# Fetching the first group of messages at the end of the previous stage, and the node rows behind the second group

**Profiler page.** The page is one execution under the profiler, slowest core; times in us unless marked ns, Lnnn a source line. Parts: engine busy times, 40 slices in busy tenths (PEclk is TensorE's granted clock), DMA queues, the critical chain, the costliest instruction groups (busy, mean ns, idle before and its releaser), DMA issues. The chain is left out here.

```text
span 3814.3 us, 61883 instructions
## 1 busy us (share of the span) xinstructions
PE 3444.2 (90%) x17745; PEld 2359.3 (62%) x17781; DVE 2574.1 (67%) x4004; ACT 2047.9 (54%) x3863; POOL 1786.3 (47%) x1886
## 2 busy tenths in 40 slices
PE   3999849999969999699999999988799998999984
PEld 2776624445658888577777777755457774467752
DVE  6998728777869999689999999842314444134446
ACT  3887625555546666466666666610127760057731
POOL 5777765455517777489999899600000000000001
PEclk9999979999989999899999999999999999999997
DMA  6333231121347777755555555444001000000000
GB/s 163 72 59 58 37 80 48 35 59 42 106 163 215 220 214 218 187 158 158 159 160 160 158 158 157 112 167 131 0 21 55 21 8 1 22 29 21 21 1 27
DMA packets 366500, 370.29 MB, mean 97 GB/s; under 512 B 191542, under 2 KB 306610, under 8 KB 365723
## 3 DMA queue, kind: packets, MB, share of 16 engines
q1 hardware_dynamic: 297674, 202.58, 18.4%
q0 software_dynamic: 58048, 159.12, 15.4%
q10 hardware_dynamic: 10640, 6.80, 0.6%
HBM read 306.25 MB, written 61.77 MB: 96 GB/s over the span
## 5 line engine op out<-in xcount | busy, mean ns | idle before, releaser
L1965 PEld LDWEIGHTS psum<-message,scaled 128*128 128x128 f32 x1992 | 378.6, 190 | 194.0 <-issue 159.6
L1965 PE MATMUL psum<-message,scaled 128*128 128x256 f32 x1992 | 484.3, 379 | 0.0
L313 PE MATMUL psum<-other_hot,attr_parts 125*96 125x512 f32 (+1 forms) x1920 | 388.9, 363 | 69.1 <-DVE other_hot L411 68.5
L1927 POOL TENSOR_SCALAR mhot<-lane,rec_m 128x128 bf16<-128x128 f16 x332 | 443.2, 1335 | 11.9
L290 POOL DMA_INDIRECT records<-stage,index x320 | 381.5, 1192 | 131.6 <-issue 130.3
L1997 ACT ACTIVATE scaled<-mhot,rec_m 128x128 f32<-128x128 bf16 x1328 | 419.8, 390 | 2.4 <-POOL mhot L1927 2.4
L313 PEld LDWEIGHTS psum<-other_hot,attr_parts 125*96 125x96 f32 x1920 | 287.4, 165 | 170.3 <-issue 59.0
L1917 POOL DMA_INDIRECT xsrc<-xs_d,rec_m x332 | 340.8, 1026 | 98.1 <-issue 56.1
L1628 POOL DMA_INDIRECT source<-p_d,rec_h x332 | 318.3, 959 | 114.2 <-issue 103.2
L1986 ACT ACTIVATE left<-psum 128x512 f32<-128x512 f32 x332 | 198.2, 597 | 305.8 <-PE psum L1949 305.8
L2446 DVE CUSTOM_DVE_ANT_0 s<-psum,near_by 128x1280 f32<-128x1280 f32 x160 | 232.2, 1489 | 187.0 <-PE psum L2350 177.0
(11 more groups left out here) (292 smaller groups left out, 6636.7 us busy)
## 6 DMA issues: line engine op xcount, KB each, us to landing
stack<-stack_d SPq DMA_DIRECT2D x332, 128.0 KB, 3.6
stack_d<-parts SPq DMA_DIRECT2D x166, 128.0 KB
features<-in_edge_attr SPq DMA_DIRECT2D x20, 750.0 KB
near_by<-by_target_d SPq DMA_DIRECT2D x20, 640.0 KB, 4.1
w<-in_L_gnn_W SPq DMA_DIRECT2D x24, 512.0 KB, 4.2
records<-blank ACTq DMA_DIRECT2D x1, 6640.0 KB, 34.4
record<-records SPq DMA_DIRECT2D x83, 80.0 KB
rec_h<-records SPq DMA_DIRECT2D x83, 80.0 KB
```

Source lines behind the costliest of these rows:

```text
L313: mm = nc.tensor.matmul(ps_sums[:, c0:c0 + cw], parts[n.two][:, j, f], hot[f % HOTS][:, c0:c0 + cw], start=n.fixed and n.g == 0 and f == 0 ...
L1927: nc.gpsimd.tensor_scalar(hot[n.two][:, t], k.lane[:], record[n.slot][:, t, C_KEY:C_KEY + 1], None, ALU.is_equal).then_inc(hot_ready, 1)
L1965: last = nc.tensor.matmul(by_kind[:, 0:2 + m:1 + m], scaled[t][:, 1 + m], message[t][:, 4 + m:8:3 - m], start=False, stop=t % 2 == 1 and m ...
```

**Starting point.**

| what | before |
|---|---|
| median of 3 runs | 3819.52 us |
| the profiled execution's own time | 3816.1 us |
| its span | 3814.3 us |
| VectorE's last work of the first edge stage | starts at 1580.57 us |
| VectorE's first work of the message stage | starts at 1607.32 us |
| TensorE busy, 1580 to 1590 / 1620 to 1660 us | 0.00 of 10 / 40.00 of 40 us |

**Task.**

```python
    w = ssp(edge_attr @ W_f1) @ W_f2 * (ssp(s0 @ W_s1) @ W_s2)
    w1, w2, w3, w4 = jnp.split(w, 4, axis=-1)
    x0e, x1e = split_irreps(x[edge_src])
    sh0, sh1 = (edge_sh[:, 0], edge_sh[:, 1:4])
    out0 = w1 * x0e * sh0[:, None] + w4 * (jnp.einsum('eum,em->eu', x1e, sh1) / jnp.sqrt(3.0))
    out1 = w2[:, :, None] * x0e[:, :, None] * sh1[:, None, :] + w3[:, :, None] * x1e * sh0[:, None, None]
    edge_feat = merge_irreps(out0, out1)
    out = jax.ops.segment_sum(edge_feat, edge_dst, num_segments=old_x.shape[0])
    out = out + self_x
```

**Patch.** The first group's buffers for records, source rows and stack are allocated ahead of `edge_hidden`, together with the semaphores. Behind the last store of `edge_hidden`, the sync engine issues the load of the first group's records, waits for the stores of slot 0 and issues the four loads of its stack; GpSimd waits for the records and issues the four gathers of the source rows. In `edge_messages` the first group is not fetched again. The second group's load comes first there, behind the wait for all stores, then the own rows, then the third group. VectorE waits for the own rows ahead of its first addition and no longer ahead of its first message.

```diff
@@ -1611,6 +1611,12 @@
 
                 over_groups(sp, step, 3, 3)
 
+                sp.wait_ge(rec_in[0], earlier[0] + 16 * groups_in(0))
+                sp.dma_start(k.first_record[:].rearrange("p (h t) c -> p h t c", h=2), in_tiles(k.records[0:GROUP, :])
+                             ).then_inc(rec_in[0], 16)
+                sp.wait_ge(stored[0], 32 * groups_in(0))
+                fetch_stack(k, sp, Turn(0, 0, SLOTS, GROUPS), [k.first_stack], k.stack_in)
+
             @block.gpsimd
             def _(pool):
                 nc.gpsimd.memset(half[:], 0.5).then_inc(halved, 1)
@@ -1631,6 +1637,12 @@
                         ).then_inc(source_in[n.slot], 16)
 
                 over_groups(pool, gather, 0, 0)
+                pool.wait_ge(rec_in[0], earlier[0] + 16 * groups_in(0) + 16)
+                for t in range(SUB):
+                    nc.gpsimd.indirect_dma_start(
+                        k.first_source[:, t, :], None, k.xs_d[:, :],
+                        bass.IndirectOffsetOnAxis(ap=k.first_record[:, t, C_OTHER:C_OTHER + 1].bitcast(I32), axis=0)
+                    ).then_inc(k.message_source_in[0], 16)
 
             @block.tensor
             def _(pe):
@@ -1840,6 +1852,14 @@
                 over_groups(dve, step, 1, 2)
 
 
+def fetch_stack(k, sp, n, stack, stack_in):
+
+    for blk in range(4):
+        sp.dma_start(stack[n.slot][32 * blk:32 * blk + 32].rearrange("r h s c -> r (h s) c"),
+                     k.stack_d[bass.ds(n.g * 256 + blk % 2 * 128, 128), :]
+                     .rearrange("(b r) c -> r b c", r=32)).then_inc(stack_in[n.slot], 16)
+
+
 def edge_messages(k, summed_x):
 
 
@@ -1848,10 +1868,11 @@
         def sb(name, shape, dt=F32):
             return ctx.enter_context(nc.sbuf_tensor(name, shape, dt))
 
-        record = [sb(f"rec_m{b}", [P, SUB, REC]) for b in range(SLOTS)]
-        source = [sb(f"xsrc{b}", [P, SUB, D]) for b in range(SLOTS)]
-
-        stack = [sb(f"stack{b}", [P, 2, 2, GROUP // 2]) for b in range(SLOTS)]
+
+        record = [k.first_record] + [sb(f"rec_m{b}", [P, SUB, REC]) for b in range(1, SLOTS)]
+        source = [k.first_source] + [sb(f"xsrc{b}", [P, SUB, D]) for b in range(1, SLOTS)]
+
+        stack = [k.first_stack] + [sb(f"stack{b}", [P, 2, 2, GROUP // 2]) for b in range(1, SLOTS)]
         hot = [sb(f"mhot{b}", [P, SUB, P], BF16) for b in range(2)]
         scaled = [sb(f"scaled{t}", [P, 4, P]) for t in range(SUB)]
         left = [sb(f"left{b}", [P, 4, P]) for b in range(2)]
@@ -1861,8 +1882,7 @@
         message = [sb(f"message{t}", [P, 8, P]) for t in range(SUB)]
 
         rec_in, earlier = k.rec_in, [2 * 16 * groups_in(b) for b in range(SLOTS)]
-        stack_in = [k.sem(f"m_stack_in{b}") for b in range(SLOTS)]
-        source_in = [k.sem(f"m_source_in{b}") for b in range(SLOTS)]
+        stack_in, source_in = k.stack_in, k.message_source_in
         own_in, hot_ready, weights_in, left_out = k.sem("m_own_in"), k.sem("m_hot"), k.sem("m_weights"), k.sem("m_left")
         message_ready, sent, scaled_ready = k.sem("m_ready"), k.sem("m_sent"), k.sem("m_scaled")
         outer_done, added = k.sem("m_outer"), k.sem("m_added")
@@ -1879,13 +1899,16 @@
         with nc.Block() as block:
             @block.sync
             def _(sp):
-                for b in range(SLOTS):
-                    sp.wait_ge(k.stored[b], groups_in(b) * 32)
-
                 def fetch(near):
                     n = near(2)
-                    if not n.exists():
+                    if not n.exists() or n.fixed and n.g == 0:
                         return
+                    if n.fixed and n.g == 1:
+                        for b in range(SLOTS):
+                            sp.wait_ge(k.stored[b], groups_in(b) * 32)
+                    if n.fixed and n.g == 2:
+                        sp.dma_start(summed_x[:].rearrange("p (t c) -> p t c", c=D),
+                                     k.xs_d.rearrange("(t p) c -> p t c", p=P)).then_inc(own_in, 16)
                     if n.reaches(SLOTS):
 
                         sp.wait_ge(sent, (n.g - SLOTS + 1) * SUB)
@@ -1893,14 +1916,8 @@
                         sp.wait_ge(source_in[n.slot], 64 * n.round)
                     sp.dma_start(record[n.slot][:].rearrange("p (h t) c -> p h t c", h=2),
                                  in_tiles(k.records[bass.ds(n.g * GROUP, GROUP), :])).then_inc(rec_in[n.slot], 16)
-                    for blk in range(4):
-                        sp.dma_start(stack[n.slot][32 * blk:32 * blk + 32].rearrange("r h s c -> r (h s) c"),
-                                     k.stack_d[bass.ds(n.g * 256 + blk % 2 * 128, 128), :]
-                                     .rearrange("(b r) c -> r b c", r=32)).then_inc(stack_in[n.slot], 16)
-
-
-                sp.dma_start(summed_x[:].rearrange("p (t c) -> p t c", c=D),
-                             k.xs_d.rearrange("(t p) c -> p t c", p=P)).then_inc(own_in, 16)
+                    fetch_stack(k, sp, n, stack, stack_in)
+
                 over_groups(sp, fetch, 2, 0)
 
             @block.gpsimd
@@ -1929,7 +1946,7 @@
 
                 def step(near):
                     for t in range(SUB):
-                        if near(2).exists():
+                        if near(2).exists() and not (near(2).fixed and near(2).g == 0):
                             gather(near(2), t)
                         if near(1).exists():
                             one_hot(near(1), t)
@@ -2010,7 +2027,6 @@
             @block.vector
             def _(dve):
                 v = nc.vector
-                dve.wait_ge(own_in, 16)
 
                 def tile(n, t):
                     e = n.g * SUB + t
@@ -2033,6 +2049,8 @@
 
                 def add(n, half):
                     dve.wait_ge(sent, n.g * SUB + 2 * half + 2)
+                    if not n.reaches(1) and half == 0:
+                        dve.wait_ge(own_in, 16)
                     if n.reaches(1) or half == 1:
 
                         dve.wait_ge(added, 2 * n.g + half)
@@ -2598,6 +2616,11 @@
         k.values = k.room[:, 0:TILES * D].rearrange("p (t d) -> p t d", t=TILES)
         with ExitStack() as tensor_layer:
             tensor_nodes(k, tensor_layer)
+            k.first_record, k.first_source, k.first_stack = (
+                tensor_layer.enter_context(nc.sbuf_tensor(n, [P] + shape, F32)) for n, shape in (
+                    ("rec_m0", [SUB, REC]), ("xsrc0", [SUB, D]), ("stack0", [2, 2, GROUP // 2])))
+            k.stack_in = [k.sem(f"m_stack_in{b}") for b in range(SLOTS)]
+            k.message_source_in = [k.sem(f"m_source_in{b}") for b in range(SLOTS)]
             edge_hidden(k)
             summed_x = tensor_layer.enter_context(nc.sbuf_tensor("summed_x", [P, TILES * D], F32))
             edge_messages(k, summed_x)
```

**Effect.** Run time stayed within half a per cent, down by 0.27%.

The kernel with the change takes 3808.26 us in the median (3804.29 to 3810.51), before it took 3819.52 us. The ratio is 0.9973 with a 95% interval of 0.9963 to 0.9983, which is a gain of about 10 us (6 to 14 us): small, but clear of the measurement's uncertainty. The two medians lie 11.3 us apart, since the ratio goes by the fast runs alone; one execution of the kernel before took 11705 us and is not one of them. The span of the profiled execution fell from 3814.3 to 3806.1 us.

What follows compares the result with a forecast made beforehand. The prediction took the load chain at the seam, then a full TensorE, as the bound. Of 14 us at the first message, 10 stay at the second group, less 2 or 3: 3819.5 - 8 = 3811.5 us, between 3804 and 3819.

Steps and rivals of the forecast that it cites:

- 8 us of gain forecast: Whole kernel: the time falls from 3819.5 to 3811.5 us, a gain of about 8 us.
- The chain at the seam: End of first edge stage: own rows need 10.8 us, first record queues behind, GpSimd gathers only from 1595.28, VectorE idles 26.33 us.
- The early gathers end near 1590: End of first edge stage: four gathers at about 1.2 us each; engines meet afterwards, first message 14 us earlier than 1607.32.
- The third group's record is late behind the own rows: Message stage: record lands near 1607, second group's first summing matmul comes near 1613 instead of 1622.65, leaving 10 us.
- the sentence on the other side: Message stage: engines meet 7 us later, own rows compete with gathers, late third record stalls TensorE; 3822 us, no separate chance.
- The third group's source rows land near 1619 or 1620: Message stage, third group: gathered source rows arrive then, which may take back 2 or 3 us more of the gain.
- A start earlier by some us brings the end forward by as much: Message stage from 1620 on: TensorE is busy 40.00 of 40 us at full clock, so an earlier start carries through fully.

**Why the prediction was right where it was, and where it was off.**

The main cause of the gain is the order of the loads in the sync engine's queue. Before, the 2560 KB of the nodes' own rows stood ahead of the first group's record; GpSimd had that record 11.5 us after its issue, the four gathers of source rows came behind it, and VectorE's first message started 26.8 us after its last work of the edge stage. With the order alone changed and nothing fetched ahead, the record was there after 2.8 us, the first message came at 17.0 us, and the kernel took 3806.62 us against 3816.56 us before (ratio 0.9972), as much as the whole change gains in its own comparison (0.9973). With the early fetch alone (the first group loaded at the end of the stage before, the own rows still ahead of all other loads of the message stage) it took 3816.14 us (ratio 1.0003).

**The time: 8 us of gain forecast, about 10 us measured.** Right, with 3808.26 us inside 3804 to 3819. That it came so close is in part luck: the steps below show misses that cancel, and the seam itself gave 6.6 us up to the 21st addition into `summed_x`; the rest came from places that the forecast did not speak of.

**The chain at the seam: own rows, then the record, then the gathers, then the first message.** Right, and shown by the two halves run apart.

**The early gathers end near 1590, only then can the engines meet, and the first message starts near 1593 or 1594, 14 us earlier.** The first message came at 1594.29, 13.0 us earlier, of which 0.6 us is an earlier end of the edge stage in this trace. The gathers ended sooner than said and the meeting came later: the last early gather's issue ended at 1588.36, the next stage's first work on the sync engine and TensorE was at 1592.4, 4.0 us behind it. With these gathers put back into the message stage, its first issue came 8.3 us sooner after the edge stage's end, and the kernel took 3802.31 us (ratio 0.9966). The forecast counted what the early gathers win at the first message but did not ask how the order alone would do. It does as well: of the change's two halves only the order shows a gain.

**The third group's record is late behind the own rows, which leaves 10 us at the second group.** Right in mechanism; the size was off by some 2 to 4 us. The own rows took 14.4 us to land instead of the 10.8 us carried over. GpSimd had the third record at 1610.77 (forecast 1607), the second group's one-hot came at 1611.81 (1609), its first summing matmul at 1614.61 (1613) instead of 1622.65: 8.0 us were left and not 10. What goes with the longer landing is gathers on their way at the same time: 9.9 us at the start of the edge stage and 10.8 and 11.5 us at the seam with no gathers beside it, 14.4 us beside one group's, 17.2 and 17.4 us beside two groups'. The Trainium skill, "DMA: Bandwidth & Descriptors", section "Issuing engines are not separate DMA queues", says that DMAs of the sync engine and of GpSimd end on the same 16 DMA engines and interleave. The traces agree in the other direction too: the second group's last gather was issued by 1602.64 and its data were there at 1610.63, 8.0 us later, where with the own rows moved out of this stretch it took 3.9 us.

**The second group's source rows.** The sum did not have this term; only the sentence on the other side named the competition of own rows and gathers, and put its worst case at TensorE standing for all that was won. VectorE stood 7.47 us for these rows and TensorE 3.24 us. But the wait for the rows and GpSimd's wait for the third record ended within 0.2 us of each other (1610.63 and 1610.77), so the rows are not the cause alone: the second group's one-hots were ready for scaling only at 1613.28, and by that row the summing matmul at 1614.61 could have come about 1 us sooner at most, had the source rows been there in time (an estimate). With the own rows out of this stretch both waits shrank together (3.38 us and none), and the 21st addition came 5.1 us earlier (130.4 against 135.5 us), so the own rows cost that much even at their new place.

**The third group's source rows land near 1619 or 1620 and take back 2 or 3 us more.** They came later, at 1622.06, but took back less: TensorE stood 0.54 us for them, and the third group's first summing matmul was at 1626.10 instead of 1633.11, 7.0 us earlier, so 1.0 us was taken back. So the forecast left 2 us too much at the second group and took 1 to 2 us too much away at the third; the two misses nearly cancel, and its 8 us stand beside 7.0 us, or 6.4 us counted from the edge stage's end.

**"A start earlier by some us brings the end forward by as much. Nothing else changes."** Right within 2 to 3 us. To the 21st addition the gain is 6.6 us, to the last 8.5 us, in the span 8.2 us. The first difference lies in the steady stretch, which ran at two rates: 209.1 to 209.2 us for 40 additions in the kernel before, in the one with the early gathers put back into the message stage and in the one with the own rows loaded a stage earlier, 208.5 us in the others. It follows neither half of the change. Over the whole stage it makes 2 us, and its cause stays open. Behind the stage 1.6 us are won in the 40 transposes of `summed_x`, which took 4.56 us instead of 6.19 us. That is TensorE's clock: in the 6 or 7 us around them it was granted 1.00 with the change and 0.76 before, behind the same 2.1 us of idle time. This too follows neither half: the transposes were fast with the order alone and with the own rows a stage earlier, and slow with the early fetch alone and with the early gathers put back. With the 0.6 us ahead of the seam that makes 10.7 us, and 2.5 us are lost again in all that follows, which is not explained here.

**What to carry to other kernels.**

At the seam of two stages, look first at what stands ahead of the first small load in its queue: a large load that is needed late belongs behind the small ones that start the work, and in the kernel before that order alone was worth 10 us. Where it stands then still has a price, here 5.1 us at the 21st addition; whether it does better behind more groups, or issued by another engine, was not tried. Moving such a load to an earlier stage helps only where nothing small and urgent follows it there. Work that is put at the end of a stage, behind which all engines meet, can delay all of them; here four gathers cost 8.3 us of the meeting, brought the first message 3.1 us forward (14.3 against 17.4 us), and by the 21st addition nothing of that was left (135.5 against 133.8 us, one trace each).

**What the runs showed of the hardware that was not expected.**

- Issuing a load can itself take long. Four stack loads of 128 KB took the sync engine 1.88 us to issue with nothing large ahead of them. Behind the own rows they took 3.14 us (kernel before) and 2.75 us (early fetch alone) while no gathers ran, and 5.95 us (kernel after), 7.79 us (early gathers put back) and 8.74 us (order alone) while gathers ran. What holds the engine in that time was not tried. The Trainium skill, "DMA: Bandwidth & Descriptors", section "Queues, rings and completion order", says that each DMA engine takes the descriptors of one ring in order; the record that arrives after 2.8 us without the own rows ahead and after 11.5 us with them agrees.
- After the four early gathers the engines met 4.0 us behind the end of the last gather's issue, while with no gather at the stage's end the sync engine's next issue followed 0.5 us after its last (1582.75 to 1583.26). Where the trace has their landing (early fetch alone) it came 3.1 to 3.4 us after the issue, so a meeting that waits for the gathered data would fit, but that was not tried.
- TensorE's granted clock at the seam was at the lower level (0.50, so 1.2 GHz) in every kernel here after its idle stretch, and at the upper one (1.00) in all from 1620 us to 2460 us. Between 1600 and 1620 us it was 0.67 before and 0.93 after. An early first matmul alone does not bring it up: with the early fetch alone TensorE began as early as in the kernel after (1592.35 and 1592.37), but stood 10.28 us again for the own rows, and the clock was 0.67 as well.
